# First linear attention of an eight-layer kernel: biases as a product with a row of ones, a division on another engine, a shorter ternary weight

## What was changed

The biases bq, bk, bv are loaded as one row of 384 numbers (FIRST), ahead of all other loads. TensorE multiplies a row of ones with each, 512 columns wide, into the banks where the key, value and query products then accumulate. DVE reads maxima and differences straight from those banks. ACT copies the values out. POOL divides the queries, behind their transposes; the exponentials, undivided, are what is transposed, and so `D_inv` takes the scale away from the product (the added `q` is the divided one). Products of keys with values no longer wait for the queries. In both ternary weights the pair "subtract w, add w" is gone.

```diff
 # POOL
             pool.wait_ge(sem["a1_qk"], 2)
+            pool.wait_ge(sem["a1_qt_ps"], 1)
+            q = QK[:, 0, :, :].rearrange("p b (h d) -> p (b h) d", h=H)
+            pool.tensor_tensor(q, q, QKR[:, 0:64].unsqueeze(2).to_broadcast([128, 64, HD]), ALU.mult).then_inc(sem["a1_qk"], 1)
...
             step(pool.tensor_tensor(half, ABS[:, 1, :], half, ALU.subtract))
-            step(pool.tensor_tensor(half, half, w, ALU.subtract))
-            step(pool.tensor_tensor(half, half, w, ALU.add))
 # ACT
+            act.wait_ge(*ready("ones"))
+            wait("kv_ps", 2)
+            copy(VV[0:S2, :, 0:D], bank4(0, 128, S2), "a1_vv")
 # DVE
-                dve.wait_ge(loaded["rows"], 16)
...
                 after("kv_ps", 1)
-                dve.tensor_tensor(kq, bank4(3, 128, S2), BC[0:S2, BK0, :].unsqueeze(1).to_broadcast([S2, NB, D]),
-                                  ALU.add).then_inc(sem["a1_k"], 1)
-                after("k", 1)
-                step(dve.tensor_reduce(high, heads, AX.X, ALU.max))
-                dve.tensor_tensor(heads, heads, high.unsqueeze(2).to_broadcast([S2, 64, HD]), ALU.subtract).then_inc(sem["a1_k"], 1)
-                after("kv_ps", 2)
-                dve.wait_ge(*ready("ones"))
-                dve.tensor_tensor(VV[0:S2, :, 0:D], bank4(0, 128, S2), BC[0:S2, BV0, :].unsqueeze(1).to_broadcast([S2, NB, D]),
-                                  ALU.add).then_inc(sem["a1_vv"], 1)
+                step(dve.tensor_reduce(high, raw, AX.X, ALU.max))
+                dve.tensor_tensor(heads, raw, high.unsqueeze(2).to_broadcast([S2, 64, HD]), ALU.subtract).then_inc(sem["a1_k"], 1)
...
-                dve.tensor_tensor(q, bank4(2), BC[:, BQ0, :].unsqueeze(1).to_broadcast([128, NB, D]), ALU.add).then_inc(sem["a1_q"], 1)
+                raw = bank(2).rearrange("p (x d) -> p x d", d=HD)
+                dve.tensor_reduce(QKM[:, 0:64], raw, AX.X, ALU.max).then_inc(sem["a1_q"], 1)
...
                 dve.reciprocal(QKR[:, 0:64], QKS[:, 0:64]).then_inc(sem["a1_qk"], 1)
-                after("qk", 2)
-                dve.tensor_tensor(qheads, qheads, QKR[:, 0:64].unsqueeze(2).to_broadcast([128, 64, HD]),
-                                  ALU.mult).then_inc(sem["a1_qk"], 1)
...
                 after("o", 2)
+                after("qk", 3)
                 dve.tensor_tensor(OO[:, :, :], OO[:, :, :], QK[:, 0, :, :], ALU.add).then_inc(sem["a1_o"], 1)
                 step(dve.tensor_tensor(ABS[:, 0, :], ABS[:, 0, :], half, ALU.subtract))
-                step(dve.tensor_tensor(ABS[:, 0, :], ABS[:, 0, :], w, ALU.subtract))
-                step(dve.tensor_tensor(ABS[:, 0, :], ABS[:, 0, :], w, ALU.add))
                 step(dve.tensor_tensor(ABS[:, 0, :], ABS[:, 0, :], SCL[0], ALU.mult))
 # PE
+                pe.wait_ge(*ready("ones"))
+                pe.wait_ge(loaded["first"], 16)
+                for k, row, n in ((3, BK0, S2), (0, BV0, S2), (2, BQ0, N)):
+                    mm(bank(k, 0, T, n), ONE[0:1, 0:n], FIRST[:, D * row:D * row + D].unsqueeze(1).to_broadcast([1, NB, D]),
+                       start=True, stop=False)
...
-                warm_up(2, 5)
+                warm_up(5, 5)
...
                 after("vv")
-                after("qk", 3)
...
+                after("exp")
                 inc(flip(2, QK[:, 0]), "qt_ps")
 # queue of loads
+            sp.dma_start(FIRST[:, :], t["rows"][0:1, 0:3 * D]).then_inc(loaded["first"], 16)
             load("x", X[:, :, :])
```

More of the change, by code:

```diff
@@ L79, in per @@
         PER[f"{stage}_{name}"] = n
-per("a1", mv=9, rs=3, xn=3 * NB, xn_ps=3, xnt=3, xb=1, kv_ps=2, k=2, vv=1, kexp=1, kn=3, q_ps=1, q=3, exp=1, qk=3,
+per("a1", mv=9, rs=3, xn=3 * NB, xn_ps=3, xnt=3, xb=1, kv_ps=2, k=1, vv=1, kexp=1, kn=3, q_ps=1, q=2, exp=1, qk=3,
     kvs_ps=2, qt_ps=1, kvm=1, qt=1, num_ps=2, o=3, ot_ps=1, ot=1, proj_ps=1, x=2, h_ps=4, relu=4, sq=4, dn_ps=1,
@@ L153, in build @@
         sem = semaphores("", PER)
-        loaded = semaphores("loaded_", ("x", "ct", "early", "rows", "c", "keep", "mid", "tiny", "mask", "late", "select",
+        loaded = semaphores("loaded_", ("x", "ct", "early", "rows", "c", "keep", "mid", "tiny", "mask", "late", "select", "first",
                                         "w1", "w2", "bounce0", "bounce1"))
@@ L223, in build @@
         PASS = sb("PASS", [128, 3])
+        FIRST = sb("FIRST", [1, 3 * D])
         X = sb("X", [128, NB, D])
@@ L450, in _ @@
             last.then_inc(by("betas"), 1)
-            w, half, scale = mid("pj"), HALF[:, 1, :], SCL[1]
+            half, scale = HALF[:, 1, :], SCL[1]
             pool.wait_ge(*ready("compared"))
             step(pool.tensor_tensor(half, ABS[:, 1, :], half, ALU.subtract))
-            step(pool.tensor_tensor(half, half, w, ALU.subtract))
-            step(pool.tensor_tensor(half, half, w, ALU.add))
             pool.tensor_tensor(WPJ[:, :, :].rearrange("p c d -> p (c d)"), half, scale, ALU.mult).then_inc(by("wpj"), 1)
@@ L559, in _ @@
             act.activation(KHL["a2"][:, 0, :], CT[:, :, :].rearrange("p b n -> p (b n)"), ACT.Copy).then_inc(by("k2h"), 1)
+            act.wait_ge(*ready("ones"))
+            wait("kv_ps", 2)
+            copy(VV[0:S2, :, 0:D], bank4(0, 128, S2), "a1_vv")
             kq = QK[0:S2, 1, :, :]
-            wait("k", 2)
+            wait("k")
             act.activation(kq, kq, ACT.Exp).then_inc(sem["a1_kexp"], 1)
@@ L565, in _ @@
             copy(ANT[:, :, :], bank4(1), "a1_xnt")
-            act.wait_ge(*ready("ones"))
             act.wait_ge(*ready("tiny_ps"))
@@ L573, in _ @@
             act.activation(ABS.rearrange("p a f -> p (a f)"), RAW[:, 0:2 * F0], ACT.Abs).then_inc(by("abs"), 1)
-            wait("q", 3)
+            wait("q", 2)
             act.activation(QK[:, 0, :, :], QK[:, 0, :, :], ACT.Exp).then_inc(sem["a1_exp"], 1)
@@ L893, in a1 @@
                 norm(v, "a1", 0, x)
-                dve.wait_ge(loaded["rows"], 16)
                 kq = QK[0:S2, 1, :, :]
                 heads = kq.rearrange("p b (h d) -> p (b h) d", h=H)
+                raw = bank(3, 0, T, S2).rearrange("p (x d) -> p x d", d=HD)
                 high, total, inverse = (m[0:S2, 64:128] for m in (QKM, QKS, QKR))
                 after("kv_ps", 1)
-                dve.tensor_tensor(kq, bank4(3, 128, S2), BC[0:S2, BK0, :].unsqueeze(1).to_broadcast([S2, NB, D]),
-                                  ALU.add).then_inc(sem["a1_k"], 1)
-                after("k", 1)
-                step(dve.tensor_reduce(high, heads, AX.X, ALU.max))
-                dve.tensor_tensor(heads, heads, high.unsqueeze(2).to_broadcast([S2, 64, HD]), ALU.subtract).then_inc(sem["a1_k"], 1)
-                after("kv_ps", 2)
-                dve.wait_ge(*ready("ones"))
-                dve.tensor_tensor(VV[0:S2, :, 0:D], bank4(0, 128, S2), BC[0:S2, BV0, :].unsqueeze(1).to_broadcast([S2, NB, D]),
-                                  ALU.add).then_inc(sem["a1_vv"], 1)
+                step(dve.tensor_reduce(high, raw, AX.X, ALU.max))
+                dve.tensor_tensor(heads, raw, high.unsqueeze(2).to_broadcast([S2, 64, HD]), ALU.subtract).then_inc(sem["a1_k"], 1)
                 q = QK[:, 0, :, :]
@@ L912, in a1 @@
                 after("q_ps")
-                dve.tensor_tensor(q, bank4(2), BC[:, BQ0, :].unsqueeze(1).to_broadcast([128, NB, D]), ALU.add).then_inc(sem["a1_q"], 1)
+                raw = bank(2).rearrange("p (x d) -> p x d", d=HD)
+                dve.tensor_reduce(QKM[:, 0:64], raw, AX.X, ALU.max).then_inc(sem["a1_q"], 1)
                 after("q", 1)
-                dve.tensor_reduce(QKM[:, 0:64], qheads, AX.X, ALU.max).then_inc(sem["a1_q"], 1)
-                after("q", 2)
-                dve.tensor_tensor(qheads, qheads, QKM[:, 0:64].unsqueeze(2).to_broadcast([128, 64, HD]),
+                dve.tensor_tensor(qheads, raw, QKM[:, 0:64].unsqueeze(2).to_broadcast([128, 64, HD]),
                                   ALU.subtract).then_inc(sem["a1_q"], 1)
@@ L956, in a1 @@
                 dve.wait_ge(*ready("compared"))
-                w, half = RAW[:, 0:F0], HALF[:, 0, :]
+                half = HALF[:, 0, :]
                 for h in range(2):
@@ L1402, in a1 @@
                     for b in range(NB):
-                        last = mm(bank(k, 128 * b, 128 * b + 128, S2), CT[:, b, :], early(w), start=True, stop=True)
+                        last = mm(bank(k, 128 * b, 128 * b + 128, S2), CT[:, b, :], early(w), start=False, stop=(b == NB - 1))
                     inc(last, "kv_ps")
@@ L1412, in a1 @@
                    stop=True).then_inc(by("tiny_ps"), 1)
-                warm_up(2, 5)
+                warm_up(5, 5)
                 after("xnt", 1)
                 for b in range(NB):
-                    last = mm(bank(2, 128 * b, 128 * b + 128), ANT[:, b, :], early("wq0"), start=True, stop=True)
+                    last = mm(bank(2, 128 * b, 128 * b + 128), ANT[:, b, :], early("wq0"), start=False, stop=(b == NB - 1))
                 inc(last, "q_ps")
```

## What the kernel has to compute

```python
# layer 1, linear attention; x (32,128,128), y = ctx (32,120,128), 16 heads of 8
q = softmax(heads(layernorm(x) @ Wq.T + bq), axis=-1)    # over the 8 of a head
k = softmax(heads(y @ Wk.T + bk), axis=-1)
v = heads(y @ Wv.T + bv)
D_inv = 1 / sum(q * k_cumsum, axis=-1)
out = q + einsum(q, einsum(k, v)) * D_inv
x = x + out @ Wp.T + bp
# layer 2: weights made ternary; the same is done with w_proj
scale = clip(mean(abs(w_fc), axis=1), 1e-5)
tern = clip(round(w_fc / scale), -1, 1)
w = w_fc + (tern - w_fc)
h = layernorm(x) @ (w * scale).T + gate * (layernorm(x) @ v.T @ fast_b.T @ u.T)
x = x + bitlinear(relu(h) ** 2, w_proj)
```

## Baseline

| | |
|---|---|
| measured, three runs | 357.67 us median, 345.68 to 375.57 |
| the profiled execution's own time | 346.27 us |
| its span, slowest core (others from 339.3) | 344.4 us |
| busy over the span: PE, DVE, ACT, POOL | 84%, 60%, 56%, 37% |
| chain that ended last: PE, DVE, ACT, POOL | 59%, 18%, 11%, 4% |

### Profiler output for the unedited kernel

How to read it: one execution, slowest core, us unless ns; L and a number is a source line. 1 busy time by engine, 2 the same in 40 slices (tenths; PEclk the granted TensorE clock), 3 DMA queues, 4 the chain that set the end, 5 groups by cost and what they waited for, 6 DMA issues and landing times.

```text
span 344.4 us, 6297 instructions; the slowest of 8 cores (339.3 to 344.4 us)
## 1 busy us (share of the span) xinstructions
PE 287.7 (84%) x2411; PEld 200.6 (58%) x2411; DVE 208.1 (60%) x528; ACT 192.4 (56%) x408; POOL 127.8 (37%) x133
## 2 busy tenths in 40 slices
PE   0888498779999998989877977799987779799993
PEld 0744146346888884446733753689874468556663
DVE  1598854474777675565648882333324674568996
ACT  2221231825988872366618967688871589245652
POOL 2336194062000003047424853445441168136563
PEclk9996879999999999899769999899999865589999
DMA  7994000041157550000000000000000000000000
GB/s 146 295 331 178 1 0 1 2 188 56 29 218 242 181 190 0 2 0 2 3 3 0 0 2 0 1 2 0 2 4 0 2 2 2 2 0 0 3 2 30
DMA packets 3364, 18.26 MB, mean 53 GB/s; under 512 B 639, under 2 KB 895, under 8 KB 1799
## 3 DMA queue, kind: packets, MB, share of 16 engines
q1 hardware_dynamic: 3191, 17.63, 15.7%
q10 hardware_dynamic: 144, 0.25, 0.3%
HBM read 17.61 MB, written 0.26 MB: 52 GB/s over the span
## 4 chain that ended last, share of the span: by engine, by line
PE 59%; DVE 18%; ACT 11%; issue 5%; POOL 4%; DMA 2%; SPq 0%; DVEq 0%; ACTq 0%; POOLq 0%
PE PS L1740 8%; PE PS L1362 3%; ACT MA L778 3%; PE PS L1366 3%; PE PS L1368 2%; PE PS L1367 2%; DMA EAR<-in_early 2%; DVE MA L1089 2%; PE PS L1866 2%; PE PS L1733 2%; PE PS L1862 2%; PE PS L1863 2%; PE PS L1729 2%; PE PS L1850 2%; PE PS L1730 2%
## 5 line engine op out<-in xcount | busy, mean ns | idle before, releaser
L400 POOL TENSOR_TENSOR ARS<-AVE,EXPO 128x4 f32<-128x4 f32 x8 | 8.5, 1062 | 77.2 <-DVE AVE L863 77.2
L496 POOL TENSOR_TENSOR MA<-MA 120x1024 f16<-120x1024 f32 x12 | 26.1, 2187 | 28.4 <-ACT MA L687 28.3
L1740 PEld LDWEIGHTS PS<-W,MA 128*128 128x128 f32 x256 | 33.0, 192 | 4.0
L1740 PE MATMUL PS<-W,MA 128*128 128x128 f32 x256 | 33.1, 275 | 0.0
L710 ACT ACTIVATE MA<-PS,B1P 128x512 f32<-128x512 f32 x32 | 21.8, 682 | 8.7 <-PE PS L1740 5.3
L1362 PE MATMUL PS<-SELX 128*128 128x512 f16 x78 | 24.5, 458 | 1.3 <-ACT SET L637 1.3
L1089 DVE TENSOR_REDUCE MA<-PS 128x4 f32<-128x480 f32 x32 | 19.5, 652 | 9.7 <-PE PS L1595 9.6
L539 POOL TENSOR_TENSOR MA<-MA 128x512 f16<-128x512 f32 x16 | 18.5, 1158 | 16.5 <-ACT MA L820 16.5
L550 ACT ACTIVATE ANT<-PS 128x256 f32<-128x256 f32 (+2 forms) x15 | 6.4, 426 | 29.5 <-PE PS L1552 11.6
L681 ACT ACTIVATE MA<-PS 120x1024 f32<-120x1024 f32 x16 | 16.4, 1025 | 6.7 <-PE PS L1629 5.5
L550 ACT ACTIVATE MA<-PS 128x256 f16<-128x256 f32 (+5 forms) x31 | 12.2, 419 | 13.9 <-PE PS L1578 6.9
(11 more groups left out here) (372 smaller groups left out, 913.6 us busy)
## 6 DMA issues: line engine op xcount, KB each, us to landing
AA<-in_split SPq DMA_DIRECT2D x9, 1024.0 KB, 4.9
W<-in_w SPq DMA_DIRECT2D x2, 2048.0 KB, 20.2
MA<-in_mid SPq DMA_DIRECT2D x1, 1216.0 KB, 13.5
SELX<-in_select SPq DMA_DIRECT2D x1, 512.0 KB, 19.4
ROW<-in_rows SPq DMA_DIRECT2D x1, 449.0 KB, 9.2
EAR<-in_early SPq DMA_DIRECT2D x1, 384.0 KB, 7.6
X<-in_x SPq DMA_DIRECT2D x1, 256.0 KB, 5.5
LAT<-in_late SPq DMA_DIRECT2D x1, 256.0 KB, 17.5
```

Source lines behind the costliest of these rows:

```text
L496: pool.tensor_tensor(ETL[u % 3][0:S2], ET[u % 2][0:S2], ETH[u % 3][0:S2], ALU.subtract).then_inc(sem["at_etl"], 1)
L1740: last = mm(bank((4, 0)[(e - 1) % 2], N * b, N * b + N), HID[:, c, N * b:N * b + N], W2[:, e - 1, c, :], start=(c == 0 and b == 0), stop=( ...
```

## Forecast, written ahead of the run

Where the change acts, the kernel was taken as one serial chain through DVE and PE. Savings of 1.6 + 2.2 + 0.7 + 0.5 = 5.0 us off 346, less a little lost downstream, gave 341.5 us, range 336 to 350.

## Measured

New time over old: 0.9898, so faster.

The changed kernel took 348.0 us (median of 4 runs, 342.37 to 353.26) beside 352.24 us for the kernel before (4 runs, 345.68 to 375.57). Some runs of both were disturbed, with cores of a die at a lower clock; the comparison leaves these out and gives a ratio of 0.9898 (95% interval 0.9862 to 0.9934): 1.0% faster, 3.5 us of 346. The profiled execution took 343.25 us, beside 346.27 before. The forecast was 5.0 us off 346, less a little lost later on, so 341.5.

A forecast was written before the change was run, and what follows sets the result against it.

The forecast's parts named there:

- the key-value products start 1.6 us sooner: Up to the key-value products: DVE loses query bias addition and division; start near 20.9 instead of 22.46 us.
- the operations of 1.49 and 1.71 us, which ran beside it, should come nearer to 0.7 us: From key-value products to X: DVE operations beside POOL's WPJ work speed up, as WPJ ends some 2.5 us sooner.
- 2.2 us for the ternary weight: Before X: of about 3 us saved, only the slack counts, from projection's end (34.24) to X's start (36.45 us).
- 0.7 us for the first of these: Ahead of the projection: 0.7 us counted for the one operation that the projection too waits for.
- the slack behind the projection: Between projection and X: projection ended at 34.24, X began at 36.45 us, a slack of 2.2 us.
- the low-clock products: Between key-value products and X: an unbroken PE may shorten its low-clock products (1.74 us for two) by some 0.5 us.
- cost nothing: At the kernel's start: row-of-ones products run before the first weights land at 8.89 us, so they cost nothing.
- a hope that the sum did not count: Behind the row-of-ones products: PE may be faster than the 3.74 us that its first sixteen instructions took.
- the 2.9: From key-value products to X: 2.2 us of slack behind the projection and 0.7 us for the operation ahead of it.
- A little lost downstream: Behind X: a little of the 5.0 us is lost where the clock falls, giving 341.5 us.

The follow-up runs named there:

- The attention part alone: Changed kernel with the two "subtract w, add w" pairs put back, on POOL and on DVE; ratio 0.9931 (0.9883 to 0.9979) against the kernel before.

## Afterwards

### Why the prediction had the direction right and the size too large

**The main cause of the measured outcome.** The kernel became 1.0% faster because the serial chain of its first stage got shorter by 4.0 us (mean of the cores) up to the first addition to X, and that reached the end almost whole: the mean span fell by 3.6 us. Both halves contribute. Taking out only the "subtract w, add w" pairs brought X 2.0 us sooner, and in a second measurement 2.7 us sooner with a ratio of 0.9952 (interval 0.9912 to 0.9992; the first had shown 352.64 beside 352.44 us). The attention part alone brought X 1.8 us sooner and a ratio of 0.9931; the whole change, measured twice, 0.9898 and 0.9890.

**Right in size, in part by luck: the key-value products start 1.6 us sooner.** Said was that VectorE loses a bias addition and a division on the chain, while a late load and the sums and fillers behind it hold TensorE until 20.84 us. Measured were 1.7 us as a mean (21.49 to 19.79) and 1.2 us on the slowest core (22.46 to 21.25). The fillers ended at 20.74 us there, as said, but the products then waited 0.50 us for VectorE's division of the keys, there and on four other cores; on the remaining three they followed the fillers at once. On the slowest core the query products had run at half pace (1.71 us, 1.05 before) and made VectorE late. The values that VectorE no longer touches were off the chain, as said.

**Wrong step: "the operations of 1.49 and 1.71 us, which ran beside it, should come nearer to 0.7 us".** The reasoning was that GpSimd loses two operations, ends WPJ 2.5 us sooner, and so no longer slows the VectorE operations beside it. The sum counted 2.2 us for the ternary weight and 0.7 us for the first of these, the addition of the queries, which the projection waits for. The second, a subtraction, fell to 0.68 us. The first did not: a mean of 1.45 us before and 1.70 after. Before, on the slowest core, it had begun beside GpSimd's "add w" (29.86 to 31.13 us) and ended 0.55 us behind it, at 31.68; the making of WPJ began only at 31.21. The forecast moved GpSimd's work forward and left the addition where it stood; but the attention part moves the addition forward as well (2.7 us), so that it meets the product for WPJ, which starts some 0.1 us ahead on every core. With that product held back until X was done, the addition took 0.69 us on all cores, X came 1.4 us sooner, and the ratio was 0.9820. The Trainium skill, "SBUF — State Buffer", section "SBUF: two separate sides", says that a VectorE operation with two SBUF inputs and a GpSimd operation that reads SBUF take a shared port pair in turn: the one that starts first has it for its whole instruction. The trace agrees: GpSimd's product ran from 27.80 to 29.06 us and VectorE's addition, begun at 27.92, ended at 29.61, which is 0.55 us behind it.

**Two terms that exclude each other, in this order of work.** The forecast added 0.5 us for TensorE's products at low clock, which come just ahead of that addition, to the 0.7 us for the addition itself. With the pairs taken out alone, the addition took 0.69 us on the ten cores (of sixteen, two traces) where the numerator's products took 2.13 us, and 1.68 to 1.71 us on the six where they took 1.15. In the changed kernel they took 1.15 us on all eight cores, and the addition met GpSimd on all eight. Where the products are fast, the addition comes sooner and meets GpSimd's work: the gain of the one term costs the other.

**Also in that term: the slack behind the projection.** The prediction took the projection's length as fixed at 1.16 us. It became a mean of 1.96 us (1.51 before), and on every core X waited for the projection rather than for VectorE. On the slowest core its granted clock was 1.00 before and 0.50 after, while the products behind the key-value products took the other way (0.64 before, 1.00 after). This goes with the attention part: with that part alone the projection took 2.01 us, with the pairs out alone 1.33 and 1.42. In the kernel with WPJ held back it took 1.22 us, and core 7 was granted 1.00 in it. Why the clock falls where it falls was not tried. Between the addition's start and X the change gained 1.25 us (6.34 to 5.09) where 2.9 were counted. The kernel with WPJ held back, which has neither the meeting nor the slow projection, needs 3.35 us there, 3.0 less than before: the count of 2.9 holds once both are gone.

**Too small: the low-clock products.** 0.5 us were counted for an unbroken TensorE. The product for the low-rank weight and the numerator's products went from 1.68 and 1.76 us to 1.12 and 1.15 (means), 1.2 us; 1.0 us of it arrived, as the addition of the queries starts 2.7 us sooner where the key-value products start 1.7 sooner. TensorE had idled 1.6 to 3.4 us ahead of the key-value products on every core before, and idled at most 0.5 us there after.

**Wrong in part: row-of-ones products "cost nothing".** That was read from the slowest core, whose weights landed at 8.89 us. On the others they land from 6.2 us on, and the products hold TensorE until 7.7 us. Added unused to the kernel before, they kept every core from starting its keys before 7.68 us; the mean start moved from 7.53 to 8.52 us, a part of which was weights that landed late (ratio 1.0030, interval 0.9982 to 1.0079). Nor did they leave TensorE faster, a hope that the sum did not count: the sixteen instructions behind them took 3.58 to 3.77 us. With the biases back on VectorE the rest of the change measured 0.9897, though its key-value products started 0.6 us later than in the changed kernel: what the row of ones costs and what the saved addition (0.69 us) brings were not told apart in time.

**The sum.** Forecast to X: 1.6 + 2.9 + 0.5 = 5.0 us. Measured: 1.7 + 1.25 + 1.0 = 4.0 us. So the whole miss lies in the 2.9, and the 0.5 that was too small hid some of it. Behind X, 0.9 us came by the end of layer 2, 1.1 us went in layer 3, and 0.2 us later on; on the slowest core both go with the granted clock (0.62 to 1.00, and 1.00 to 0.55). "A little lost downstream" was so. The forecast started from 346 us, close to the profiled execution's 346.27; that time and the measured ratio give 342.7 us, 1.2 above the forecast 341.5.

### What to carry to other kernels

When work is taken from two engines at once, move both timelines before saying that their operations no longer meet. Here an addition on VectorE moved 2.7 us forward and a product on GpSimd 4.1 us, and they met on every core, where before they had on two; one wait on the engine with slack set them apart. Read from all cores, not from the slowest, when the first weights land before calling early work on TensorE free. Half a per cent needs several rounds when the slowest of eight cores sets the time: one kernel's cores spread over 9.5 us.

### What the hardware showed that was not expected

- Early products from a single row did not bring TensorE to full pace here. Six instructions of 512 columns took 5.44 us without a break (0.91 us each; of two instructions of that width later, 1.02 us together), and the sixteen instructions of 128 columns behind them took 3.74 us, 0.23 us each, against 0.13 in the query products before: half pace, as at the lower of the two levels, 1.2 GHz. The granted clock is shown as 1.00 in that whole stretch, so that row does not tell this state. The Trainium skill, "TensorE: Matmul & The Clock Gate", section "What's actually happening", says that the default state is throttled and that activity releases it. The durations agree with a throttled start: 9.2 us of unbroken work at half pace, the first 5.4 us of it from one row.
- Two copies of four numbers per partition on GpSimd took 2.01 us beside VectorE's comparisons and 0.38 us where these did not run. Here nothing on the chain waited for them.
